# GpSimd's gathers in a graph network: loops written out, index columns read in place

### Which function is being tuned?

```python
# x: (50000, 256); src, dst: (25000,), sorted by dst; edge_type_16: (25000,)
x = layernorm(x + sage(x))      # mean of x[src] by dst, @ W_l.T + b_l + x @ W_r.T, relu, + x
x = layernorm(x + rgcn(rgcn(x)))  # twice: x @ root + bias + per-relation means @ block-diagonal W[r]
x = layernorm(x + conv(x))      # mean by src of (x @ W + b)[dst]
x = layernorm(x + gat(gcn(x)))  # gcn: norm-weighted sums; gat: attention weights, then weighted sums

def sage(x):
    summed = segment_sum(x[src], dst, N)
    agg = summed / maximum(segment_sum(1, dst, N), 1)[:, None]
    return relu(agg @ W_l.T + b_l + x @ W_r.T) + x
```

### What was edited?

Three GpSimd programs are rewritten, those of the edge pass, of the node pass and of the attention. Their hardware loops become Python loops, so every gather is an instruction of its own; with the tile's number known when the program is built, the gather's index operand is the column of the resident table itself. The staging tiles, the copies into them on ScalarE, VectorE and GpSimd, and the waits on `idx_ready` go. In the edge passes the gather now waits for `msg_ready` of the slot's round before, in the attention for a signal of VectorE's last read. The loops of the other engines stay.

```diff
@@ edge_pass @@
-                gidx = sb("gidx_" + name, [P, SLOTS], I32, tmp)
...
-                    def gather(i, k):
-                        pool.wait_ge(idx_ready[k].sem, idx_ready[k].at(i + 1))
-                        pool.nop(nofuse=True)
+                    def gather(n):
+                        i, k = divmod(n, SLOTS)
+                        pool.wait_ge(msg_ready[k].sem, msg_ready[k].at(i))
                         pool.indirect_dma_start(
                             out=rows[:, k, :], out_offset=None, in_=table[:, :],
-                            in_offset=bass.IndirectOffsetOnAxis(ap=gidx[:, k:k + 1], axis=0),
+                            in_offset=bass.IndirectOffsetOnAxis(ap=o.gather[:, n:n + 1], axis=0),
                             bounds_check=N - 1, oob_is_err=False).then_inc(gathered[k].sem, 16)
...
-                    if rel is not None:
-                        all_tiles(pool, (SLOTS - 2, gather), (0, halve))
+                    if rel is None:
+                        for n in range(T):
+                            gather(n)
                     else:
-                        all_tiles(pool, (0, gather))
+                        for n in range(SLOTS - 2):
+                            gather(n)
+                        for n in range(T):
+                            if n + SLOTS - 2 < T:
+                                gather(n + SLOTS - 2)
+                            if n % 2 == 0:
+                                halve(n)
...
-                    def next_index(i, k):
-
-                        act.wait_ge(msg_ready[k].sem, msg_ready[k].at(i))
-                        act.copy(gidx[:, k:k + 1], o.gather[:, bass.ds(i * SLOTS + k, 1)]).then_inc(idx_ready[k].sem, 1)
@@ node_pass @@
-                    def gather(i, s, n, pp, r):
+                    for n in range(NBATCH + 1):
+                        i, s = divmod(n, BSLOTS)
+                        pp, r = (P, R) if n < NBATCH else (REST, 1)
                         pool.wait_ge(batch_done[s].sem, batch_done[s].at(i))
-                        pool.nop(nofuse=True)
-                        pool.tensor_copy(ends[0:pp, s, 0:r], o.ends[0:pp, bass.ds(n * R, r)]).then_inc(idx_ready[s].sem, 1)
-                        pool.wait_ge(idx_ready[s].sem, idx_ready[s].at(i + 1))
-                        pool.nop(nofuse=True)
                         for q in range(r):
                             pool.indirect_dma_start(
                                 out=inp[s][0][0:pp, q, :], out_offset=None, in_=ins[0][0][:, :],
-                                in_offset=bass.IndirectOffsetOnAxis(ap=ends[0:pp, s, q:q + 1], axis=0),
+                                in_offset=bass.IndirectOffsetOnAxis(ap=o.ends[0:pp, n * R + q:n * R + q + 1], axis=0),
                                 bounds_check=EP + P - 1, oob_is_err=False).then_inc(gathered[s].sem, 16)
-                    batches(pool, (0, gather))
@@ attention @@
-                    with pool.Fori(0, ITERS) as i:
-                        for k in range(SLOTS):
-                            pool.wait_ge(idx_ready[k].sem, idx_ready[k].at(i + 1))
-                            pool.nop(nofuse=True)
...
+                    for n in range(T):
+                        i, k = divmod(n, SLOTS)
+                        pool.wait_ge(row_used[k].sem, row_used[k].at(i))
+                        for j, idx in enumerate((ed.gather, ed.dst)):
...
-                            dve.tensor_copy(gidx[:, k, 0:1], ed.gather[:, bass.ds(i * SLOTS + SLOTS + k, 1)])
-                            ins = dve.tensor_copy(gidx[:, k, 1:2], ed.dst[:, bass.ds(i * SLOTS + SLOTS + k, 1)])
-                            ins.then_inc(idx_ready[k].sem, 1)
...
+                            ins.then_inc(row_used[k].sem, 1)
```

More of the change, by code:

```diff
@@ L793, in _, with halve @@
                 def _(pool):
-                    def gather(i, k):
-                        pool.wait_ge(idx_ready[k].sem, idx_ready[k].at(i + 1))
-                        pool.nop(nofuse=True)
+                    def gather(n):
+                        i, k = divmod(n, SLOTS)
+                        pool.wait_ge(msg_ready[k].sem, msg_ready[k].at(i))
                         pool.indirect_dma_start(
                             out=rows[:, k, :], out_offset=None, in_=table[:, :],
-                            in_offset=bass.IndirectOffsetOnAxis(ap=gidx[:, k:k + 1], axis=0),
+                            in_offset=bass.IndirectOffsetOnAxis(ap=o.gather[:, n:n + 1], axis=0),
                             bounds_check=N - 1, oob_is_err=False).then_inc(gathered[k].sem, 16)
-                    def halve(i, k):
-                        if k % 2:
-                            return
+                    def halve(n):
+                        i, k = divmod(n, SLOTS)
                         pool.wait_ge(prod_ready[k].sem, prod_ready[k].at(i + 1))
@@ L861, in _ @@
                     if matrix is None:
-                        all_tiles(act, (0, weigh), (SLOTS, next_index))
+                        all_tiles(act, (0, weigh))
                     else:
-                        all_tiles(act, (4, weigh), (SLOTS + 4, next_index), (0, turn_out))
+                        all_tiles(act, (4, weigh), (0, turn_out))
                         act.wait_ge(pe_step.sem, pe_step.at(2))
@@ L991, in edge_pass @@
                 for k in range(SLOTS):
-                    for c in (idx_ready, acc_ready, msg_ready):
+                    for c in (acc_ready, msg_ready):
                         c[k].close(ITERS)
@@ L1058, in node_pass @@
                 own = sb(f"own_{name}", [P, BSLOTS, R], F32, tmp)
-                ends = sb(f"ends_{name}", [P, BSLOTS, R], I32, tmp)
                 xT = sb(f"xT_{name}", [P, 2, PAIRS, 512], F32, tmp)
@@ L1273, in node_pass @@
                     stored[s].close(16 * rounds(s))
-                    for c in (batch_done, batch_out, acc_ready, idx_ready):
+                    for c in (batch_done, batch_out, acc_ready):
                         c[s].close(rounds(s))
@@ L1331, in attention @@
             BIG = 1e30
+            row_used = idx_ready
             with ExitStack() as tmp:
@@ L1334, in attention @@
                 junk = sb("att_junk", [P, SLOTS, 3, D], BF16, tmp)
-                gidx = sb("gidx_att", [P, SLOTS, 2], I32, tmp)
                 score = sb("score", [P, 3, T], F32, tmp)
@@ L1346, in _ @@
                 def _(pool):
-                    with pool.Fori(0, ITERS) as i:
-                        for k in range(SLOTS):
-                            pool.wait_ge(idx_ready[k].sem, idx_ready[k].at(i + 1))
-                            pool.nop(nofuse=True)
[L1351 to L1355, removed]
+                    for n in range(T):
+                        i, k = divmod(n, SLOTS)
+                        pool.wait_ge(row_used[k].sem, row_used[k].at(i))
+                        for j, idx in enumerate((ed.gather, ed.dst)):
+                            pool.indirect_dma_start(
+                                out=rowa[:, k, j, :], out_offset=None, in_=y3[:, :],
+                                in_offset=bass.IndirectOffsetOnAxis(ap=idx[:, n:n + 1], axis=0),
+                                bounds_check=N - 1, oob_is_err=False).then_inc(gathered[k].sem, 16)
@@ L1372, in _ @@
-                    with dve.Fori(0, ITERS - 1) as i:
-                        for k in range(SLOTS):
-                            tile(i, k)
-                    for k in range(SLOTS):
-                        tile(ITERS - 1, k, more=False)
+                    with dve.Fori(0, ITERS) as i:
+                        for k in range(SLOTS):
+                            dve.wait_ge(gathered[k].sem, gathered[k].at(i * 32 + 32))
+                            for h, (j, v) in enumerate(((0, va), (1, va), (1, vb))):
+                                ins = dve.scalar_tensor_tensor(junk[:, k, h, :], rowa[:, k, j, :], 1.0, v[:, :], ALU.mult, ALU.mult,
+                                                               accum_out=score[:, h, bass.ds(i * SLOTS + k, 1)])
+                            ins.then_inc(row_used[k].sem, 1)
```

### Where does the old version spend its time?

The page is one execution under the profiler, slowest core; times in us unless marked ns, Lnnn a source line. Parts: engine busy times, 40 slices in busy tenths (PEclk is TensorE's granted clock), DMA queues, the critical chain, the costliest instruction groups (busy, mean ns, idle before and its releaser), DMA issues. The chain is left out here.

```text
span 7762.3 us, 118126 instructions
## 1 busy us (share of the span) xinstructions
PE 4682.2 (60%) x20832; PEld 3211.5 (41%) x20832; DVE 4674.4 (60%) x14919; ACT 2802.3 (36%) x7598; POOL 5215.6 (67%) x5383
## 2 busy tenths in 40 slices
PE   5654453597888978889899890000287700006888
PEld 1211111376765667766566670000166600004555
DVE  7655554776777844478677664553355444545766
ACT  0233121474554323333355672335333300153444
POOL 0477676276777867778677676776666577676654
PEclk9655555698998999999999995555589955557998
DMA  1000000266884468754699766776677633367887
GB/s 17 6 2 2 6 2 8 69 195 227 274 269 143 140 208 270 267 169 140 230 354 351 249 194 232 271 267 192 186 251 249 229 100 100 106 203 255 296 294 255
DMA packets 568698, 1411.74 MB, mean 182 GB/s; under 512 B 166037, under 2 KB 324434, under 8 KB 568642
## 3 DMA queue, kind: packets, MB, share of 16 engines
q0 software_dynamic: 215840, 524.84, 23.8%
q1 hardware_dynamic: 296066, 578.31, 22.2%
q10 hardware_dynamic: 56736, 308.03, 10.1%
HBM read 940.06 MB, written 470.69 MB: 182 GB/s over the span
## 5 line engine op out<-in xcount | busy, mean ns | idle before, releaser
L1093 POOL DMA_INDIRECT in_n<-seg_d,ends_n x1955 | 2030.4, 1039 | 777.2 <-issue 495.1
L1137 ACT COPY xT_n<-ps_n 128x512 f32<-128x512 f32 x975 | 509.0, 594 | 1908.4 <-PE ps_n L1112 1904.7
L1124 PE MATMUL ps_n<-w_g,xT_n 128*128 128x256 f32 x3128 | 891.7, 430 | 134.5 <-DVE u_n L1217 134.0
L1124 PE MATMUL ps_n<-w_root,xT_n 128*128 128x256 f32 x3128 | 839.6, 410 | 95.1 <-DVE u_n L1214 94.9
L1150 ACT ACTIVATE u_n<-u_n,scale_n 128x256 f32<-128x256 f32 x1564 | 796.3, 595 | 2.1 <-ACT u_n L1150 1.9
L797 POOL DMA_INDIRECT rows_e<-x,gidx_e x600 | 608.0, 1013 | 229.8 <-issue 152.2
L1124 PEld LDWEIGHTS ps_n<-w_g,xT_n 128*128 128x128 f32 x3128 | 616.7, 209 | 277.1 <-issue 150.3
L980 PE MATMUL ps_e<-acc_e,carry_d 128*128 128x260 f32 x10 | 4.6, 546 | 1143.5 <-DVE acc_e L900 871.7
L1214 DVE TENSOR_TENSOR u_n<-ps_n,in_n 128x512 f32<-128x512 f32 x588 | 402.9, 685 | 482.1 <-DMA in_n<-seg_d,ends_n 461.9
L1124 PEld LDWEIGHTS ps_n<-w_root,xT_n 128*128 128x128 f32 x3128 | 586.1, 199 | 224.1 <-issue 94.9
L610 POOL DMA_INDIRECT sorted_lo<-outrec_lo,to_lo x400 | 391.9, 980 | 323.3 <-ACT to_lo L548 302.0
(11 more groups left out here) (355 smaller groups left out, 9806.8 us busy)
## 6 DMA issues: line engine op xcount, KB each, us to landing
in_n<-x SPq DMA_DIRECT2D x195, 768.0 KB
seg_d<-acc_e SPq DMA_DIRECT2D x800, 130.0 KB
in_n<-x SPq DMA_DIRECT2D x130, 780.0 KB
x<-u_n ACTq DMA_DIRECT2D x130, 768.0 KB
y<-u_n ACTq DMA_DIRECT2D x130, 768.0 KB
in_n<-y SPq DMA_DIRECT2D x130, 768.0 KB
x<-u_n ACTq DMA_DIRECT2D x65, 780.0 KB
in_n<-in_x_dram SPq DMA_DIRECT2D x65, 768.0 KB
```

Source lines behind the costliest of these rows:

```text
L1093: pool.indirect_dma_start(out=inp[s][0][0:pp, q, :], out_offset=None, in_=ins[0][0][:, :], in_offset=bass.IndirectOffsetOnAxis(ap=ends[0:p ...
L1124: last = pe.matmul(out_ps[0:pp, g, q * D:(q + 1) * D], xT[:, s % 2, g, z:z + pp], matrix[:, c, :], start=(bias is None and c == 0), stop=( ...
L1137: last = act.copy(xT[:, s % 2, g, 0:m * D], turn_ps[:, g, 0:m * D])
```

### How long did it take before?

| | before |
|---|---|
| time, median of 3 (lowest to highest) | 7755.18 us (7753.11 to 7758.37) |
| span of the profiled execution | 7762.3 us |
| its instructions | 118,126 |
| GpSimd (POOL) busy | 5215.6 us, 67% |
| TensorE (PE) busy | 4682.2 us, 60% |
| VectorE (DVE) busy | 4674.4 us, 60% |
| ScalarE (ACT) busy | 2802.3 us, 36% |
| gathers of the node passes (L1093) | 1955 + 391, 2030.4 + 408.8 us busy |
| gathers of the edge passes (L797) | 600 + 400 + 200, 608.0 + 401.5 + 210.3 us busy |
| gathers of the attention (L1352) | 400, 402.4 us busy |
| index copies of the node passes (L1089) | 330 + 66 |
| DMA | 1411.74 MB, mean 182 GB/s |

### What was expected?

The prediction took GpSimd to set the pace almost everywhere in the node passes. Its terms summed as 7755 - 180 - 10 - 25 + 20 = 7560 us, with a range of 7490 to 7650 us.

### What happened to the run time?

New time over old: 0.9703, so faster.

| | before | after |
|---|---|---|
| time, median (lowest to highest) | 7755.17 us (7753.11 to 7758.37) | 7520.31 us (7511.44 to 7533.57) |
| ratio after to before | | 0.9703, 95% interval 0.9689 to 0.9716 |
| span of the profiled execution | 7762.3 us | 7531.7 us |
| instructions | 118,126 | 110,509 |
| GpSimd busy | 5215.6 us | 5103.8 us |

The account below looks back on a forecast made before the run.

Parts of the forecast that it names:

- Pace and price of a batch: Node passes: without the copy and its wait, a GpSimd batch of six gathers takes 7.80 us instead of 8.55, 0.74 less.
- n0, n1 and n3: Three node passes: nearly the whole 65 x 0.74 = 48 us saved in each, as TensorE and DMA leave room in n1.
- n4: Node pass: counted like n0, n1 and n3, nearly the whole 48 us saved.
- the four passes: Node passes n0, n1, n3 and n4 together: about 180 us saved in all.
- n2: Node pass: 10 us saved at most, as TensorE is busy 559 of 560 us and DMA 0.98.
- n5: Node pass: 25 us saved, as GpSimd already waits for slots there.
- count half: In n5 a slot's round trip includes the copy, so half the saving was counted, 25 us.
- Edge passes and attention: Nothing gained: ScalarE and VectorE made the index copies beside GpSimd, whose gathers stay at 1.30 us.
- The absence of a loop gives nothing by itself: GpSimd's gathers: the 0.30 us gap stays, since the gather written out ahead of the loop has it too.
- Fuller queues give 20 us back: DMA queues: being fuller after the change, they may cost 20 us of the gain.
- The rival, slower fetches of straight-line code: Some 3,950 written-out gathers: fetching adds 0.10 us each, 395 us, giving about 7935 us; slower by over 0.2%: 0.05.

### Why was the prediction right, and where its terms missed?

The main cause of the 235 us is that in each node batch GpSimd waited for its own copy of six indices. A gather that follows another starts 0.30 us after that one's end. With the copy between them it started 1.04 us after it: 0.20 us for the copy, 0.84 us until the wait for it was over. With that copy and wait put back into the changed kernel, its loops still written out, the kernel took 7717.7 us, so they are worth 196 us of the 230 that the ratio gives. With the loop and the copy both kept, and the copy made one batch earlier, so that nothing waited for it, the kernel took 7575.2 us against 7753.8. Most of the cost was the hand-over, the time from the end of the copy until the instruction that waits for it starts, and not the copy itself, the loop or the number of instructions. In the mean of n1 the copy and its wait cost 0.81 us, and the copy that was made ahead 0.15 us. The Trainium skill (GPSIMD Engine Reference, section 2.1 Instruction dispatch) says that consecutive instructions of this engine are no barrier to each other and that a reader has to wait for the completion of what another core wrote; by that rule this wait was needed as long as the gathers read the staging tile. No run here leaves it out; what the traces show is its price, a gap of 0.84 us in place of 0.30.

- **Pace and price of a batch (forecast 0.74 us less).** Right in mechanism, near in size. In n1 the gaps before gathers fell from 154.8 to 118.9 us for the same 391 gathers (the start of the pass left out), and 17.5 us of copies went; with 1 us of faster gathers that is 54 us, or 0.82 us a batch. The term that was too small is the copy: the one row showed 0.20 us, but their mean in n1 was 0.27 us, as some took longer (0.67 us at most over the span). In n3, where the mean was 0.20 us, GpSimd's stretch became 48.5 us shorter, which is 0.73 us a batch.
- **n0, n1 and n3 (forecast 48 us each).** Right: 49, 54 and 48 us. GpSimd waited for no slot there before or after; waits named so after the change are at most 0.3 us long, which is the gap of any gather.
- **n4 (forecast as n0, n1 and n3).** Wrong: 20 us in the traces, and with the change in n4 alone the kernel gained 24 us (15 to 34). The kernel before already waited 46 us for free slots there; once GpSimd had some 51 us less to do, these waits were 77 us, net of the 0.30 us that each of them holds. The step that failed was to count four passes as equal from the row of one: n4 waited for slots and n1 did not. The sum hid some of this, as it had 180 us for the four passes where four times 48 are 192; they gave 171.
- **n2 (forecast 10 us at most).** Right: 2 us, and for one of the two reasons given, a full TensorE. After its first load had landed it was busy for 584.5 us before and 583.9 us after, and waited for under 2 us in both kernels, at a mean granted clock of 0.98. GpSimd's own stretch became 19 us shorter, but the next stage started 37 us after it and not 21.
- **n5 (forecast 25 us).** Too small: 50 us in the traces, and 46 us (33 to 59) with the change in n5 alone. The step that failed was to count half. With n5 alone changed GpSimd had some 49 us less to do, and its waits for slots, net of the 0.30 us that each now holds, were 115 us where they had been 113: nearly all of the saving reached the end. Of the chain of waits that ends last, only part runs through the copies: in the kernel before it passes 27 of the 66, and 27 times 0.74 us are 20 us, so by this reading the copy in the slots' round trip accounts for less than half. TensorE's matmuls took 24% of that chain over n5 before, and 12% after the whole change. It was busy for 608 of 690 us at a granted clock of 0.91; with n5 alone changed it was busy for 590 us at 0.94, and with the whole change for 579 us at 0.95 (1.0 is 2.4 GHz, 0.5 is 1.2 GHz). Its instructions are nearly the same in number, so its busy time became 17 to 28 us shorter as the clock was higher. That the clock is what kept the waits from growing was not tested; the cause of the second half stays open.
- **Edge passes and attention (forecast nothing).** Nearly right: with the change there alone the kernel took 7740.5 us against 7753.8, some 12 us. Their gathers kept a pace of 1.30 us, and e1 and the attention kept their lengths. In that kernel's trace n5, with unchanged code, was 24 us shorter than before; whether the 12 us lie there is open.
- **"The absence of a loop gives nothing by itself".** A little wrong. Between the kernel with only the edge passes and the attention changed (ratio 0.9984) and the one with all loops written out but the copies kept (0.9956) lie some 22 us. The gap behind the copy is 0.80 us in place of 0.84, and 394 times 0.04 to 0.06 us would be 16 to 24 us; but in the traces n5 alone holds 12 of the 26 us between the two, so the split is not shown. After a plain gather the gap is 0.30 us with and without a loop.
- **Fuller queues give 20 us back.** Wrong: in n1 the share rose from 0.79 to 0.88 and the mean gather went from 1.034 to 1.032 us. In n2, at a share of 0.98, TensorE waited for under 2 us after its start. So neither pass lost time to the queues.
- **The rival, slower fetches of straight-line code (7935 us).** It did not happen. The instruction queue moved 97 packets where it had moved 42, and no gather of the node passes waited longer than 0.7 us for nothing the profile shows, where the looped kernel's longest was 1.2 us. With n5 alone changed one such gap of 3.8 us stands in n5; a fetch may be behind it, but there is only this one.

The measured 7520 us lie in the range of 7490 to 7650 us, and 40 us below the forecast of 7560. In the traces the four passes gave 9 us less than the sum had and n2 8 us less; n5 gave 25 us more, the queues took none of their 20 us, and the rest of the program gave 6.5 us. So the main step, the price of the hand-over, was right by its mechanism, while it was partly luck that the four passes' term came so close: n4's miss of 28 us met a sum rounded down by 12 us and a larger gain in n1.

### What carries over to other kernels?

An instruction that waits for the one just before it on its own engine can cost several times the work: look in the timeline for a short instruction followed by a gap longer than its neighbours'. Either read the source in place, or do the short work one step ahead, so that the wait is over when it is reached; the second kept the loop here and gave three quarters of the gain. Before one saving is multiplied by the number of passes, read from each pass's own rows how much its engine already waits and whether another engine is full, for there the rest is lost (n4 by its waits, n2 by a full TensorE). And before two sums of waits are compared, see whether both hold the gap that the instruction has anyway.

### What did the hardware show that was not expected?

- A copy of 0.19 us that was made a batch ahead costs GpSimd only about 0.06 us between two gathers, as the gap behind it is 0.16 us and not 0.30; in the mean of n1, with some longer copies, it is 0.15 us. The same happens behind the additions of 1.28 us in e1, where the next gather starts after 0.16 us.
- The wait for a copy on the engine itself leaves a gap of 0.84 us in a loop and of 0.80 us in straight-line code, where a plain gather follows after 0.30 us in both.
- More than doubling the fetched code of the program (0.34 to 0.79 MB in the instruction queue) left the gaps between GpSimd's gathers at 0.30 us.
- One pass with unchanged code took GpSimd 689, 666 and 688 us in the traces of three kernels that differ elsewhere (n5; the 666 us with changed edge passes). Whether that is chance or an effect of the other passes is open, so a single trace of such a pass has to be backed by timed rounds.
